# Maxima of the scores from products over 32 rows, in four PSUM banks shared with the transposed scores

### Which function is being tuned?

```python
x = x + tanh(g_xattn[0]) * xattn0(layernorm(x), ctx, mask, ...)   # heads 16 x 16, x is (16, 256, 256), ctx (16, 77, 256)
x = x + tanh(g_ffn[0])   * moe0(layernorm(x), ...)                # 8 experts, top 2, and a shared expert
x = x + tanh(g_xattn[1]) * xattn1(ctx, ctx, layernorm(x), ...)    # no mask, no biases of q, k, v
x = x + tanh(g_ffn[1])   * moe1(layernorm(x), ...)                # 16 experts, top 2 with a capacity

def xattn0(x, memory, mask, wq, bq, wk, bk, wv, bv, wo, bo):
    q = split_heads(x @ wq.T + bq) / sqrt(16)
    k, v = split_heads(memory @ wk.T + bk), split_heads(memory @ wv.T + bv)
    logit = where(mask, -inf, einsum('bhqd,bhkd->bhqk', q, k))
    out = einsum('bhqk,bhkd->bhqd', softmax(logit), v)
    return merge_heads(out) @ wo.T + bo
```

### What was edited?

The contraction of `peaks` goes from 64 to 32 rows: four row groups at once, two heads (154 columns) each, written to banks 0 to 3, which `scores` uses too; a call is now one half of the channels (`w`) with both query tiles, two calls a batch. So `peaks` waits for the exponential of the scores that lay in the banks, and `scores` waits for the reduction of the maxima. The maxima are split into three bf16 parts in 12 columns of each 32 (`parts`), turned in bf16, and subtracted by one bf16 product. `weigh` writes banks 4 and 5, the projection and the turned maxima share bank 6. `query`, `project`, `keys`, the query copy and the residual come in halves; the bias is added by GpSimd ahead of the residual; the split of the shared expert's weights moves into the first attention layer; the last batches have an order of their own; the order of all engines is new. Two matrices of constants change with it.

The diff, cut to its core. The lines taken out stand in the kernel above; here are mostly those put in and those kept, less deeply indented.

```diff
-sel = sb("sel", [P, 2, KC, SK], F32R)
+sel = sb("sel", [P, 2, KC, SK], BF16)
-    Kbd = [tmp(att, f"Kbd{k}", [P, KC, HG, SK]) for k in range(2)]
+    Kbd = [tmp(att, f"Kbd{k}", [P, KC, 2, SK]) for k in range(2)]
-    peak = tmp(att, "peak", [P, TB, P])
-    pkT = tmp(att, "pkT", [P, 2, S], F32R)
+    peak = tmp(att, "peak", [P, 3, 4 * TB, 2 * KC])
+    pkb = tmp(att, "pkb", [P, TB, P], BF16)
+    pkT = tmp(att, "pkT", [P, S], BF16)
...
+    def bias(l, b):
+        pool.wait_ge(s["xn"], b + (B * l + 1))
+        pool.tensor_tensor(X[:, TB * b:TB * b + TB, :], X[:, TB * b:TB * b + TB, :],
+                           rows[:, 1 + l, :].unsqueeze(1).to_broadcast([P, TB, D]), ALU.add).then_inc(s["res2"], 1)
...
+    def shared_lo(n):
...
+        pool.tensor_tensor(lo, raw, hi, ALU.subtract).then_inc(s["sl"], 1)
...
+            for b in range(2, B + 2):
+                if b < B:
+                    mask_of(b, b % 2)
+                    ones_of(b, b % 2)
+                if 4 <= b < 10:
+                    shared_lo(b - 4)
...
+        def keys(b, k, w):
+            for z in range(2):
+                src = kT[:, w, b * SK:(b + 1) * SK] if isinstance(b, int) else kT[:, w, bass.ds(b * SK, SK)]
+                i = act.mul(Kbd[k][:, w, z, :], src, headm[:, z:z + 1])
             i.then_inc(s["kbd"], 1)
...
+        def peaks_out(b):
             act.wait_ge(s["ptps"], b + (base + 1))
+            act.copy(pkT, bank(6).bitcast(BF16)[:, 0:S]).then_inc(s["ph"], 1)
...
+            exp(b, 0, k)
             if ahead:
                 x_copy(b + 2)
+                keys(b + 2, k, 0)
+                q_copy(b + 2, k, 0)
+            exp(b, 1, k)
+            if near:
+                peaks_out(b + 1)
             if ahead:
+                keys(b + 2, k, 1)
+                q_copy(b + 2, k, 1)
             if near:
                 values(b + 1, 1 - k)
...
+        def top(b, w):
+            v.wait_ge(s["sc"], 2 * b + (2 * base + w + 1))
+            if counted(b + base):
+                v.wait_ge(s["pks"], 5 * b + 5 * base)
+            sc = ps[:, 0:4, :].rearrange("p j (t c) -> p (j t) c", t=TB)[:, :, 0:2 * SK]
+            v.tensor_reduce(peak[:, 0, :, 2 * w:2 * w + 2], sc.rearrange("p u (z s) -> p u z s", z=2),
+                            AX.X, ALU.max).then_inc(s["mx"], 1)
+        def parts(b):
+            def part(k):
+                return pkb.rearrange("p t (j r) -> p j t r", j=4)[:, :, :, 4 * k:4 * k + 4]
+            def rest(k):
+                return peak[:, k, :, :].rearrange("p (j t) c -> p j t c", j=4)
+            def link(n, i):
+                i.then_inc(s["pks"], 1)
+                v.wait_ge(s["pks"], 5 * b + (5 * base + n))
+            v.wait_ge(s["mx"], 2 * b + (2 * base + 2))
+            link(1, v.tensor_copy(part(0), rest(0)))
+            link(2, v.tensor_tensor(rest(1), rest(0), part(0), ALU.subtract))
+            link(3, v.tensor_copy(part(1), rest(1)))
+            link(4, v.tensor_tensor(rest(2), rest(1), part(1), ALU.subtract))
+            v.tensor_copy(part(2), rest(2)).then_inc(s["pks"], 1)
         def out_norm(b, w, k):
             v.wait_ge(s["pv"], 2 * b + (2 * base + w + 1))
+            if counted(2 * b + 2 * base + w):
+                v.wait_ge(s["on"], 2 * b + (2 * base + w))
+            v.reciprocal(rec, ps[:, 4 + w, S:2 * S]).then_inc(s["rec"], 1)
             v.wait_ge(s["rec"], 2 * b + (2 * base + w + 1))
+            v.tensor_tensor(oT[k][:, w, :], ps[:, 4 + w, 0:S], rec, ALU.mult).then_inc(s["on"], 1)
+        def residual(b, t):
+            v.wait_ge(s["y"], 2 * b + (2 * base + t + 1))
+            if t == 0:
+                v.wait_ge(s["res2"], b + (base + 1))
+            x = tile_of(X, b * TB + t)
+            v.scalar_tensor_tensor(x, ps[:, 6, t * D:(t + 1) * D], tg[:, l:l + 1], x, ALU.mult, ALU.add
+                                   ).then_inc(s["res"], 1)
+        def residual_pair(b, bk):
+            v.wait_ge(s["y"], 2 * b + (2 * base + 2))
+            v.wait_ge(s["res2"], b + (base + 1))
+            x = X[:, TB * b:TB * b + TB, :]
+            v.scalar_tensor_tensor(x, bank(bk).rearrange("p (t d) -> p t d", t=TB), tg[:, l:l + 1], x,
+                                   ALU.mult, ALU.add).then_inc(s["res"], 2)
...
         def step(b, k, i0=None):
             inside = not isinstance(b, int)
+            stats_of = None
+            if l == 1 and k == 0 and (inside or b // 2 + 2 < NG):
+                stats_of = i0 + 2 if inside else b // 2 + 2
+            if inside or b >= 1:
+                out_norm(b + (-1), 0, 1 - k)
+            if inside or b >= 2:
+                residual(b + (-2), 0)
+            if inside or b + 1 < B:
                 top(b + 1, 1)
+                parts(b + 1)
+            if inside or b >= 2:
+                residual(b + (-2), 1)
+            if inside or b >= 1:
                 out_norm(b + (-1), 1, 1 - k)
+            if inside or b + 3 < B:
+                if l == 1 and k == 1:
+                    rooted(i0 + 2 if inside else (b + 3) // 2)
+                norm(b + 3)
+            if inside or b + 2 < B:
+                top(b + 2, 0)
+            if inside or b >= 2:
                 moments(b + (-2))
+            if stats_of is not None:
+                batch_raw(stats_of)
+                batch_sum(stats_of)
+        def ending():
+            e, o = B - 2, B - 1
+            out_norm(e, 0, 0)
+            residual_pair(e - 1, 7)
+            out_norm(e, 1, 0)
+            moments(e - 1)
+            v.wait_ge(s["bn"], (l + 2) * NT - GT)
+            stats(3 + 2 * l, 0, NT - GT)
+            out_norm(o, 0, 1)
+            residual_pair(e, 6)
+            out_norm(o, 1, 1)
+            moments(e)
+            residual_pair(o, 7)
+            moments(o)
...
+        def query(b, w, both=False):
+            if w == 0:
+                pe.wait_ge(s["xnT"], b + (base + 1))
+            elif not both:
+                pe.wait_ge(s["q"], 2 * b + (2 * base + 1))
+            for kc in range(KC):
+                i = pe.matmul(ps[:, 7, w * S:(w + 1) * S], cols(wattn[l][:, 0, :], kc, w),
+                              xT_a[:, kc, :], start=kc == 0, stop=kc == KC - 1)
             i.then_inc(s["qps"], 1)
+        def peaks(b, k, w):
+            pe.wait_ge(s["q"], 2 * b + (2 * base + w + 1))
+            pe.wait_ge(s["kbd"], 2 * b + (2 * base + w + 1))
+            if l == 0 and w == 0:
+                pe.wait_ge(s["mk"], 3 * b + 1)
+            if isinstance(b, int) and 2 * b + w < 3:
+                if b + w:
+                    pe.wait_ge(s["mx"], 2 * base + 2 * b + w)
+            else:
+                pe.wait_ge(s["ex"], 4 * b + (4 * base + 2 * w - 4))
+            for t in range(TB):
+                for j in range(4):
+                    rows_ = slice(32 * j, 32 * j + 32)
+                    i = pe.matmul(ps[:, j, t * S:t * S + 2 * SK], qT[k][rows_, w, t * P:(t + 1) * P],
+                                  Kbd[k][rows_, w, :, :].rearrange("p z s -> p (z s)"), start=True, stop=l == 1)
                 if l == 0:
+                    for j in range(4):
+                        i = pe.matmul(ps[:, j, t * S:t * S + 2 * SK], onesr[32 * j:32 * j + 1, :],
+                                      mrow[k][32 * j:32 * j + 1, :].unsqueeze(1).to_broadcast([1, 2, SK]),
+                                      start=False, stop=True)
             i.then_inc(s["sc"], 1)
         def turn_peaks(b):
+            pe.wait_ge(s["pks"], 5 * b + (5 * base + 5))
+            if not isinstance(b, int) or b >= 3:
+                pe.wait_ge(s["res"], 2 * b + (2 * base - 4))
             for k in range(TB):
+                i = pe.transpose(bank(6).bitcast(BF16)[:, k * P:(k + 1) * P], pkb[:, k, :], identb[:, :])
             i.then_inc(s["ptps"], 1)
         def scores(b, k, w):
             if w == 0:
+                pe.wait_ge(s["ph"], b + (base + 1))
+            if isinstance(b, int) and b == B - 1:
                 pe.wait_ge(s["ex"], 4 * b + (4 * base + 2 * w))
+            else:
+                pe.wait_ge(s["mx"], 2 * b + (2 * base + w + 3))
             for z in range(2):
                 for j in range(4):
                     rows_ = slice(32 * j, 32 * j + 32)
+                    pe.matmul(ps[0:SK, j, z * S:(z + 1) * S], Kbd[k][rows_, w, z, :],
                               qT[k][rows_, w, :], start=True, stop=False)
+                for j in range(4):
+                    rows_ = slice(32 * j, 32 * j + 32)
+                    i = pe.matmul(ps[0:SK, j, z * S:(z + 1) * S], sel[rows_, z, w, :], pkT[rows_, :],
+                                  start=False, stop=True)
             i.then_inc(s["st"], 1)
         def weigh(b, k, w):
                 pe.wait_ge(s["vs"], b + (base + 1))
                 if l == 0:
                     pe.wait_ge(s["vo"], b + 1)
+            if not isinstance(b, int) or b >= 1:
+                pe.wait_ge(s["on"], 2 * b + (2 * base + w - 1))
             ones = Vo[k] if l == 0 else onesc
```

(193 more changed lines are left out.)

161 lines of the change are left out of this document (38 added, 123 removed).

### Where does the old version spend its time?

The page is one execution under the profiler, slowest core; times in us unless marked ns, Lnnn a source line. Parts: engine busy times, 40 slices in busy tenths (PEclk is TensorE's granted clock), DMA queues, the critical chain, the costliest instruction groups (busy, mean ns, idle before and its releaser), DMA issues.

```text
span 1313.7 us, 27405 instructions
## 1 busy us (share of the span) xinstructions
PE 1151.0 (88%) x9793; PEld 853.3 (65%) x9840; DVE 841.8 (64%) x1716; ACT 536.1 (41%) x1130; POOL 261.2 (20%) x265
## 2 busy tenths in 40 slices
PE   7799999985599998999999779999997639799995
PEld 4456666653499997777777445555554428688874
DVE  4566667666777774344344147777775687888876
ACT  4354544542344443444444334444442324344342
POOL 2500000003144440000000674444201041000000
PEclk9899999996799999999999989999998759999998
DMA  9600000003111114222222342222100100000000
GB/s 352 237 2 0 0 0 0 0 1 144 58 60 60 64 57 159 85 88 80 87 80 72 53 60 38 33 32 32 16 0 1 65 0 13 17 17 17 32 16 33
DMA packets 49297, 71.01 MB, mean 54 GB/s; under 512 B 5648, under 2 KB 42944, under 8 KB 48472
## 3 DMA queue, kind: packets, MB, share of 16 engines
q1 hardware_dynamic: 36392, 52.26, 11.4%
q0 software_dynamic: 12288, 16.79, 6.4%
q10 hardware_dynamic: 560, 1.21, 0.3%
HBM read 38.38 MB, written 31.46 MB: 53 GB/s over the span
## 4 chain that ended last, share of the span: by engine, by line
PE 69%; DVE 18%; issue 6%; POOL 2%; DMA 1%; ACT 1%; DVEq 1%; another core or an unknown queue 0%; POOLq 0%; SPq 0%; ACTq 0%
PE ps L1444 10%; PE ps L1572 9%; PE ps L1799 8%; DVE rec L957 7%; PE ps L1521 6%; PE ps L1927 6%; PE ps L1582 5%; PE ps L1820 4%; PE ps L1758 3%; PE ps L1546 3%; POOL X L398 2%; PE ps L1551 2%; PE ps L1660 2%; PE ps L1780 1%; DVE oT L959 1%
## 5 line engine op out<-in xcount | busy, mean ns | idle before, releaser
L398 POOL DMA_INDIRECT X<-ys_d,pos x64 | 99.9, 1560 | 253.6 <-DMA ys_d<-y3s 232.3
L957 DVE RECIPROCAL rec<-ps 128x256 f32<-128x256 f32 x64 | 112.5, 1757 | 53.0 <-PE ps L1572 53.0
L947 DVE TENSOR_REDUCE peak<-ps 128x8 f32<-128x616 f32 x128 | 102.0, 797 | 61.0 <-PE ps L1525 27.9
L1521 PE MATMUL ps<-Kbd,qT 64*128 64x308 f32 x512 | 103.7, 482 | 21.5 <-DVE peak L947 14.6
L1799 PE MATMUL ps<-w,xT 128*128 x432 | 119.0, 411 | 0.9 <-DVE xT L1271 0.6
L1927 PE MATMUL ps<-w2f,hm 128*128 128x256 f32 x768 | 109.6, 293 | 10.4 <-DVE hm L1415 10.2
L1280 DVE SCALAR_TENSOR_TENSOR y3s<-ps,tg,x3s 128x256 f32<-128x256 f32 x72 | 34.8, 483 | 116.9 <-PE ps L1820 116.9
L1444 PE MATMUL ps<-xT,w1f 128*128 128x512 f32 x384 | 100.4, 408 | 10.0 <-POOL xT L514 10.0
L1927 PEld LDWEIGHTS ps<-w2f,hm 128*128 128x128 f32 x768 | 97.9, 190 | 16.1 <-DVE hm L1415 14.8
L1444 PE MATMUL ps<-x2T,sw 128*128 128x256 f32 x768 | 102.8, 284 | 4.6 <-DVE x2T L1224 4.6
L1444 PEld LDWEIGHTS ps<-x2T,sw 128*128 128x128 f32 x768 | 97.0, 192 | 4.7 <-issue 4.7
(11 more groups left out here) (254 smaller groups left out, 2176.4 us busy)
## 6 DMA issues: line engine op xcount, KB each, us to landing
xs_d<-zero SPq DMA_DIRECT2D x1, 9216.0 KB, 41.3
xin<-xs_d SPq DMA_DIRECT2D x72, 128.0 KB, 2.0
ys_d<-y3s SPq DMA_DIRECT2D x72, 128.0 KB, 1.7
w_raw<-in_feed SPq DMA_DIRECT2D x8, 768.0 KB, 6.7
out<-X SPq DMA_DIRECT2D x8, 512.0 KB, 2.6
X<-in_x SPq DMA_DIRECT2D x1, 2048.0 KB, 16.7
X<-in_x SPq DMA_DIRECT2D x1, 1536.0 KB, 12.2
ctxT<-in_ctxT SPq DMA_DIRECT2D x1, 1232.0 KB, 8.8
```

The lines of the kernel that those rows point to most:

```text
L398: pool.indirect_dma_start(X[:, t, :], None, ys_d, bass.IndirectOffsetOnAxis(pos[:, k, t:t + 1], 0), compute_op=ALU.add).then_inc(s[key], 16)
L947: v.tensor_reduce(dst, sc, AX.X, ALU.max).then_inc(s["mx"], 1)
L957: v.reciprocal(rec, ps[:, 6, S:2 * S]).then_inc(s["rec"], 1)
L1521: i = pe.matmul(ps[:, 4 + r, 0:HG * SK], qT[k][rows_, c, t * P:(t + 1) * P], Kbd[k][rows_, c, :, :].rearrange("p j s -> p (j s)"), start=T ...
```

### How long did it take before?

| | |
|---|---|
| Median of 3 runs | 1315.76 us |
| The profiled execution's own time | 1315.55 us |
| Its span | 1313.7 us |
| TensorE busy | 1151.0 us (88%) |
| VectorE busy | 841.8 us (64%) |
| ScalarE busy | 536.1 us (41%) |
| GpSimd busy | 261.2 us (20%) |
| Chain that ended last | PE 69%, DVE 18%, issue 6% |

### What did the forecast say?

The prediction took TensorE to set the pace in both attention layers, with the ring as long as its work. Savings of 16 x 2.2 + 16 x 1.8 = 64 us, plus a few from tighter ends, gave 1250 us, range 1228 to 1284.

### What happened to the run time?

Run time went down by 7.1%.

The changed kernel takes 1223.66 us (median of 4 runs, 1222.26 to 1225.94) against 1318.22 us for the kernel before in the same session: a ratio of 0.9289, 95% interval 0.9264 to 0.9313.

The account below looks back on a forecast made before the run.

Parts of the forecast that it names:

- about 2 us less a step for the maxima: First attention layer: maxima products stream half the columns, saving about 2 us a step; about 1.5 us in the second layer.
- 0.5 for the scores: Transposed scores, attention layers: dropping one of two correction sums was estimated to save 0.5 us a step.
- a ring through the four shared banks: Attention layers: scores, exponential, maxima products, reduction in turn, twice a step; 6.0 us each, 12 us a step.
- 12.9 and 13.3 us a step: Predicted new step lengths, first and second attention layer, with VectorE sometimes late, most in the second through batch statistics.
- TensorE's own work at 12.3 us: Attention layers: TensorE's step after the savings on maxima, scores and bf16 transposes, about 12.3 us.
- the length of the second layer's step before: Second attention layer, old kernel: one step (one batch) was taken as 14.84 us, paced by TensorE.
- a gain of 1.8 us a step in the second layer: Second attention layer: the saving per step used in the forecast's sum, 16 x 1.8.
- 2.2 was taken: First attention layer: the saving per step in us used in the forecast's sum, 16 x 2.2.
- 10.5 in 160 us: First attention layer, old kernel: 42 exponentials at four a step, giving a step of about 15 us.
- the tighter ends of the stages: Ends of the stages: said to give a few microseconds more beyond the steps' gain.
- 64 forecast for the steps: Both attention layers: total step saving of 64 us, from 16 x 2.2 + 16 x 1.8.

### Why the forecast had the mechanism and missed the size

**The main cause.** The profiled execution got 93 us shorter mainly because TensorE's fixed work in a step of the attention loop got shorter. The step went from 15.38 to 12.92 us in the first layer and from 14.84 and 16.42 (alternating) to 12.25 and 13.47 us in the second. Over 32 steps that is 16 x 2.46 + 16 x 2.77 = 84 us. Some 67 us of it are TensorE's own work, and its busy time fell by 69 us in all; the other 16 us are waits that got shorter (in the first layer 0.19 us a step before and none after; in the second 2.47 us in two steps before and 0.81 after). That the new steps are made of TensorE's work was shown by issuing each maxima product of the changed kernel twice: the two extra sets a call added 1.04 us to the first layer's step and 1.05 us to the short step of the second, nearly nothing of it hidden, and 31 us to the kernel (1254.94 us).

**Forecast: about 2 us less a step for the maxima, 0.5 for the scores.** Right as a sum: in a first-layer step the maxima went from 3.59 to 1.83 us and the scores from 3.13 to 2.50. The reason given for the maxima, half the columns, was only part. Halving the columns in the kernel before took a call without masks from 0.72 to 0.47 us, not to 0.36: each call had, by an estimate from these two, about 0.22 us that don't go with its columns. The change gets the rest by turning four calls into two, each with two sets of four products, a set for each query tile (four calls of up to 0.96 us became two of 0.91).

A set of four 32-row products costs 0.26 to 0.27 us (four sets issued again added 1.04 to 1.05 us a step), about what two 64-row products with as many columns cost beyond the 0.22 us (0.25): the four run at once, each into a bank of its own. The Trainium skill, TensorEngine Tiling (Array Packing), Gotcha 1: PSUM Pressure, says that different row tiles write to different banks; the changed kernel does so (row group j writes bank j), and no run here has two groups in one bank. The Trainium skill, TensorEngine Tiling (Array Packing), Key Properties, says that changing the tiling mode drains the engine; that may lie in the 0.22 us, but no run here separates it.

**Forecast: a ring through the four shared banks as long as TensorE's own work, 12.9 and 13.3 us a step.** The forecast put TensorE's own work at 12.3 us and added 0.6 and 1.0 us because the ring (scores, exponential, maxima products, reduction, each waiting for the one before) would have VectorE come late. In the first layer 12.92 us came out, but by luck: in 150 us there the reduction waited 28.8 us for TensorE's products, the reciprocals waited for nothing, and TensorE was busy for 148.5 us and shows no wait. The ring added nothing; the 12.92 us are TensorE's own work, since the old step was 15.38 us instead of 15 and got 2.46 us shorter instead of 2.7. In the second layer 13.3 was too long (12.86 on average): TensorE's steps there start 12.45 and 13.26 us apart, so that it waits 0.81 us in every second one.

**The step that failed: the length of the second layer's step before.** The forecast read it from one pair of calls, 14.84 us apart. The steps alternate, and the next took 16.42 us, 15.63 on average. TensorE's timeline before, all its waits in two steps:

```profile
870.59 0.79 PE L1521 MATMUL ps<-Kbd,qT 64*128 64x308 f32 x4 [0.24 <-DVE peak L947]
...
875.58 1.99 PE L1582 MATMUL ps<-wattn,oT 128*128 128x256 f32 x8 [0.20 <-DVE oT L959]
...
885.42 0.79 PE L1521 MATMUL ps<-Kbd,qT 64*128 64x308 f32 x4 [0.24 <-DVE peak L947]
...
892.00 1.99 PE L1582 MATMUL ps<-wattn,oT 128*128 128x256 f32 x8 [1.79 <-DVE oT L959]
```

In every other step VectorE makes batch statistics ahead of the division of the weighted sums by their denominators (oT in these lines), so that the projection waits 1.79 us for it and not 0.20. The projection needs nothing of it: its own batch had been divided earlier in the step. By the kernel it waits because the division's input lies in bank 6, where the projection writes. The change gives the weighted sums banks 4 and 5, so the projection no longer waits for the division of the next batch: between 765 and 905 us after, no wait of TensorE is for a division.

The forecast took a gain of 1.8 us a step in the second layer; it was 2.77, worth 15.5 us more. Of these, 12.6 us are the old step's length (15.63 on average instead of 14.84) and 7.0 us the new one's (12.86 instead of 13.3); 4.2 us go the other way, since the forecast's own 14.84 and 13.3 make a gain of 1.54 and its sum took 1.8. In the first layer 2.2 was taken and 2.46 measured, 4.2 us more: the step was counted from instructions in a window, 10.5 in 160 us, too coarse.

**Why the parts alone don't give it.** The old order would have kept part of the gain. With half the columns it gained 0.96 us a first-layer step (1290.45 us), with one correction sum less 0.23 us (1308.57 us). In both a wait for VectorE's reduction stood in TensorE's timeline of the first layer that isn't there before, 0.33 and 0.23 us a step, and in the second layer that wait grew from 0.24 to 0.49 and 0.48 us. Moving the bias off VectorE isn't the reason either: put back, it left the first layer's steps at 12.92 us, and the kernel took 1226.27 us. That the new banks removed the wait of 1.79 us for the division was read from the traces and the diff, not tried alone; with half the columns in the old banks and order it stayed, at 1.78 us.

**Forecast: the tighter ends of the stages give a few microseconds.** They gave more. The second layer got 6.8 us shorter than its steps account for (51.1 against 16 x 2.77). Running the last batches in the loop's plain order cost 6.5 us over both layers (1230.15 us), and in the traces brought back 8.3 of the 15.5 us by which the two ends had got shorter. In the kernel before TensorE waited there for VectorE and was granted 0.71 of its clock between 995 and 1031 us, with 0.50, its lower level of 1.2 GHz, from 1016 us on; after the change 0.98 between 909 and 935 us. How much of the rest is the clock was not tried.

**What wasn't in the forecast at all: subtractions of GpSimd in VectorE's way.** Before the change GpSimd split the shared expert's weights right behind the first layer, and VectorE's normalisation beside it took 7.60 us for four instructions that take 1.37 us otherwise. The two subtractions take 4.50 and 2.39 us, and two of the four instructions, which start beside them, take 4.61 and 2.42. VectorE's timeline before, then after:

```profile
309.22 1.37 DVE L1072 TENSOR_SCALAR xn<-X,mean,rstd 128x256 f32<-128x256 f32 x4
310.51 7.60 DVE L1072 TENSOR_SCALAR xn4b<-X,mean,rstd 128x256 f32<-128x256 f32 x4
318.03 1.37 DVE L1072 TENSOR_SCALAR xn<-X,mean,rstd 128x256 f32<-128x256 f32 x4
```

```profile
269.32 1.37 DVE L1144 TENSOR_SCALAR xn<-X,mean,rstd 128x256 f32<-128x256 f32 x4
270.62 1.37 DVE L1144 TENSOR_SCALAR xn4b<-X,mean,rstd 128x256 f32<-128x256 f32 x4
```

The change cut the split into six pieces and put them into the attention loop, where VectorE has room. With the split alone put back the kernel took 1231.01 us, 7.4 us more, and the 7.60 us were back.

The sum: 64 forecast for the steps, + 15.5 + 4.2 for their size, + 0.5 and + 6.8 by which the two layers got shorter beyond their steps, + 7.3 in the first router, - 5.0 by which the two stages with the experts got longer, makes 93. In the profiles of the kernels here the last of those stages took 282.3 to 285.3 us; its 2.8 us lie within that, and the other 2.2 us stay unexplained.

### What carries over to other kernels?

Where one engine's fixed order paces a loop, read several steps in a row before pricing one: steps that alternate hide a wait in every second one. When products get shorter, ask which wait they were covering; an order tuned to the old lengths can give part of the gain back, so that lengths, banks and order are best moved together. And look at what GpSimd does beside VectorE: here 6.9 us of subtractions made a normalisation 6.2 us longer, and cost nothing that shows once they stood, in pieces, where VectorE waits anyway.

### What did the runs show of the hardware?

Four VectorE instructions of 0.4 us each (SBUF to SBUF, 128x256, f32) beside two GpSimd subtractions of 4.50 and 2.39 us took 7.60 us. GpSimd's subtractions started first, by 0.04 and 0.11 us, and the two VectorE instructions beside them took 4.61 and 2.42 us, each ending within 0.15 us of its subtraction; the other two took 0.4. The Trainium skill, SBUF — State Buffer, Who interferes with whom, says that VectorE in a 2-port mode contends with GpSimd for a shared pair of ports, which whoever issues first holds for the whole instruction; the trace agrees on the order and the length (4.61 beside 4.50 us, 2.42 beside 2.39), but no run here shows in which mode VectorE ran.

A call of two products on 64 rows took 0.47 us with 154 columns and 0.72 us with 308: half the columns saved a third of the time.
